# Statistics of the first layer norm issued after a group's matmuls, its squares held back

## The diff under test

The square of a chunk is no longer appended with its tail but kept in a list; the list is emptied after the whole group. The callback in the middle of a group is gone: the statistics of group g-1 are appended after all 8 chunks of group g, and behind them the squares of g. The normalization of a group is done in the next iteration, two chunks before each of the tails of oc 0 to 3; that of group 2, whose statistics come after the last group's matmuls, goes with that of group 3 into the steps between the gate/up chunks. No tail waits for a callback any more.

```diff
 # _wout_tail
-        tt(_sq_ap(oc), ybfp[:, oc * TG:(oc + 1) * TG],
-           ybfp[:, oc * TG:(oc + 1) * TG], ALU.mult, [r_ybfp[g % 2]],
-           [r_ysqc[oc]])
+        pending_sqs.append((oc, ybfp, g % 2))
...
 # wout_group, g > 0
-            held = []
             for oc in range(NCH):
                 wbf, wres = wout_slab(g, oc)
                 bank = WBANKS[wout_rr[0] % 6]
                 wout_rr[0] += 1
                 _wout_mm(g, oc, bank, wbf, wres, list(range(8)), True, True)
-                if oc < 3:
-                    held.append((oc, bank))
-                    if oc == 2:
-                        if mid_cb:
-                            mid_cb()
-                        for hoc, hbank in held:
-                            _wout_tail(g, hoc, hbank, ybfp)
-                        held = []
-                else:
-                    _wout_tail(g, oc, bank, ybfp)
-                    if oc in (4, 5):
-                        step_wout_norm()
-                        step_wout_norm()
+                if oc < 4:
+                    step_wout_norm()
+                _wout_tail(g, oc, bank, ybfp)
...
+    pending_sqs = []
...
-    def _mid_stats_wout():
+    def _flush_sqs():
+        while pending_sqs:
+            oc, ybfp_, gpar = pending_sqs.pop(0)
+            tt(_sq_ap(oc), ybfp_[:, oc * TG:(oc + 1) * TG],
+               ybfp_[:, oc * TG:(oc + 1) * TG], ALU.mult, [r_ybfp[gpar]],
+               [r_ysqc[oc]])
+
+    for g in range(NG):
+        wout_group(g)
         if prev_g[0] is not None:
             fn = ln1_group(prev_g[0])
-            prev_g[0] = None
-            for lo in range(0, NCH, 2):
-                wout_norm_stages.append(lambda fn=fn, lo=lo: fn(lo, lo + 2))
-
-    for g in range(NG):
-        wout_group(g, mid_cb=_mid_stats_wout)
+            if g < 3:
+                for lo in range(0, NCH, 2):
+                    wout_norm_stages.append(lambda fn=fn, lo=lo: fn(lo, lo + 2))
+            else:
+                pending_norm.append(fn)
+        _flush_sqs()
         prev_g[0] = g
```

More of the change, by code:

```diff
@@ L588, in ln_group @@
             for c in range(NCH):
-                tt(_sq_ap(c), bfap[:, c * TG:(c + 1) * TG], bfap[:, c * TG:(c + 1) * TG],
+                tt(_sq_ap(c), bfap[:, c * TG:(c + 1) * TG],
+                   bfap[:, c * TG:(c + 1) * TG],
                    ALU.mult, [bfres], [r_ysqc[c]])
@@ L599, in ln_group @@
         for c in range(NCH):
-            parts.append((lambda e, c=c, bs=bs: e.matmul(pb[bs], ones_ap, _sq_ap(c),
-                                                         start=(c == 0), stop=(c == NCH - 1)),
+            parts.append((lambda e, c=c, bs=bs: e.matmul(
+                              pb[bs], ones_ap, _sq_ap(c),
+                              start=(c == 0), stop=(c == NCH - 1)),
                           (r_ones, r_ysqc[c]), (r_pb[bs],)))
```

## The program it belongs to

```python
# attention-like part, q and v of x, mixed by a 3-level Haar transform
qkv = x @ W_qkv.T + b_qkv              # only q and v are used
prod = [cq[j]*wq[j] * (cv[j]*wv[j]) ..., cq[3]*cv[3]]   # wavelet bands
out = inverse_haar(prod) @ W_out.T + b_out
x = layernorm(x + out)                 # first layer norm: the change acts here
# feed-forward part, int8-valued weights, scale 1/127
h = silu(x @ w_gate.T) * (x @ w_up.T)  # 3072 hidden
x = layernorm(x + h @ w_down.T)        # mean and variance over 1024, eps 1e-5
```

## Where the time went without the edit

| | |
|---|---|
| median of 3 runs | 785.78 us (784.08 to 805.52) |
| profiled execution, own time | 786.28 us |
| its span, slowest core | 784.7 us |
| span by core | 779.6 to 784.7 us |
| granted TensorE clock by core | 0.961 to 0.970 |
| TensorE busy | 712.2 us (91%) |
| VectorE busy | 319.9 us (41%) |
| ScalarE busy | 195.2 us (25%) |

### One profiled run, no edit

How to read it: one execution, slowest core, us unless ns; L and a number is a source line. 1 busy time by engine, 2 the same in 40 slices (tenths; PEclk the granted TensorE clock), 3 DMA queues, 4 the chain that set the end, 5 groups by cost and what they waited for, 6 DMA issues and landing times.

```text
span 784.7 us, 9878 instructions; the slowest of 8 cores (779.6 to 784.7 us)
## 1 busy us (share of the span) xinstructions
PE 712.2 (91%) x3200; PEld 316.9 (40%) x3200; DVE 319.9 (41%) x524; ACT 195.2 (25%) x295; POOL 66.2 (8%) x115
## 2 busy tenths in 40 slices
PE   1699999886967999999999999999999999999980
PEld 0244444432423444444444444444444444444430
DVE  0248888757557521221221225433322211121546
ACT  1253434123322311111111232331111111123220
POOL 2011110000001011110110101001101111010000
PEclk9899999978879999999999999999999999999996
DMA  8934434243203122122252437223332225233512
GB/s 212 284 68 82 81 64 113 80 134 108 68 0 107 56 80 81 61 75 81 81 188 81 161 122 225 84 81 116 99 108 81 81 81 188 78 143 141 175 54 107
DMA packets 34513, 84.56 MB, mean 108 GB/s; under 512 B 4768, under 2 KB 4768, under 8 KB 33440
## 3 DMA queue, kind: packets, MB, share of 16 engines
q0 software_dynamic: 21696, 60.82, 26.1%
q1 hardware_dynamic: 12768, 23.11, 8.8%
HBM read 54.56 MB, written 10.49 MB: 83 GB/s over the span
## 4 chain that ended last, share of the span: by engine, by line
PE 82%; DVE 9%; DMA 4%; issue 2%; ACT 2%; SPq 0%; DVEq 0%; ACTq 0%; POOLq 0%
PE pb L781 42%; PE pb L814 21%; PE pb L367 11%; DVE t_sc L266 5%; DMA t_X<-x 4%; PE pb L594 3%; PE pb L600 2%; PE pb L517 1%; PE pb L427 1%; DVE t_fsc L266 1%; DVE t_ntmpbf L266 1%; DVE t_ntmp L266 1%; ACT t_sc L443 1%; DMA t_sc<-wgu 0%; DVE t_sc L285 0%
## 5 line engine op out<-in xcount | busy, mean ns | idle before, releaser
L781 PE MATMUL pb<-t_sc 128*128 128x512 bf16 x1536 | 333.6, 380 | 4.7 <-DMA t_sc<-wgu 4.7
L781 PEld LDWEIGHTS pb<-t_sc 128*128 128x128 bf16 x1536 | 150.6, 98 | 187.2 <-issue 7.1
L814 PE MATMUL pb<-t_h,t_mix 128*128 128x512 bf16 x768 | 166.4, 379 | 2.6 <-DVE t_h L795 2.6
L795 DVE TENSOR_TENSOR t_h<-pb,t_sg 128x512 bf16<-128x512 f32 x96 | 66.3, 691 | 232.2 <-PE pb L781 229.4
L790 ACT ACTIVATE t_sg<-pb 128x512 f32<-128x512 f32 x96 | 57.1, 597 | 254.0 <-PE pb L781 245.7
L814 PEld LDWEIGHTS pb<-t_h,t_mix 128*128 128x128 bf16 x768 | 75.0, 98 | 93.7 <-issue 3.6
L266 DVE TENSOR_TENSOR t_sc<-t_sc 128x512 bf16<-128x512 bf16 (+3 forms) x144 | 82.9, 576 | 55.3 <-ACT t_sc L834 28.6
L367 PE MATMUL pb<-t_sc 128*128 128x512 bf16 x448 | 97.0, 379 | 1.4 <-ACT t_sc L374 1.4
L760 POOL DMA_DIRECT2D t_sc<-wgu x48 | 33.8, 704 | 400.7 <-PE pb L781 290.9
L367 PEld LDWEIGHTS pb<-t_sc 128*128 128x128 bf16 x448 | 43.8, 98 | 54.5 <-issue 1.8
L517 PE MATMUL pb<-t_mix,t_sc 128*128 128x512 bf16 x256 | 57.8, 387 | 2.1 <-DVE t_mix L266 2.1
(11 more groups left out here) (44 smaller groups left out, 249.7 us busy)
## 6 DMA issues: line engine op xcount, KB each, us to landing
t_sc<-wgu POOLq DMA_DIRECT2D x48, 512.0 KB, 3.6
t_mix<-wd POOLq DMA_DIRECT2D x32, 768.0 KB, 4.1
t_sc<-wos SPq DMA_DIRECT2D x32, 256.0 KB, 3.3
t_X<-x SPq DMA_DIRECT2D x4, 1024.0 KB, 19.2
t_X<-x POOLq DMA_DIRECT2D x4, 1024.0 KB, 24.7
y<-t_X SPq DMA_DIRECT2D x8, 512.0 KB, 2.9
y<-t_fsc SPq DMA_DIRECT2D x8, 512.0 KB, 2.8
t_sc<-wq POOLq DMA_DIRECT2D x8, 256.0 KB, 4.5
```

Of the source, the lines that this page charges most:

```text
L781: lambda e, bank=bank, wsel=wsel, k=k, g=g, wgubf_ap=wgubf_ap: e.matmul(pb[bank], wgubf_ap[:, wsel * 1024 + 128 * k: wsel * 1024 + 128 * ( ...
L795: (lambda e, hsl=hsl, sgap=sgap, ubank=ubank: e.tensor_tensor(out=hsl, in0=pb[ubank], in1=sgap, op=ALU.mult), (r_pb[ubank], r_sg[pidx]), ( ...
L814: lambda e, bank=bank, hc=hc, gi=gi, wdbf_ap=wdbf_ap: e.matmul(pb[bank], wdbf_ap[:, 128 * hc:128 * (hc + 1)], h[:, hc * 1024 + gi * TG: hc ...
```

## Expected

Out-projection was taken as bound by VectorE and a handshake with TensorE; without it, VectorE's 9.7 us, group 1 to near 185, then 21.3 us each for two groups end at about 228 instead of 251.63: 24 us gained, 762 us, 80% range 754 to 769.

## Measured

New time over old: 0.9633, so faster.

| | before | changed |
|---|---|---|
| median of 8 runs | 786.44 us | 756.82 us |
| ratio of the comparison, 95% interval | | 0.9633 (0.9621 to 0.9646) |
| span of the profiled execution, slowest core | 784.7 us | 755.6 us |
| span by core | 779.6 to 784.7 us | 751.5 to 755.6 us |
| granted TensorE clock by core | 0.961 to 0.970 | 0.980 to 0.986 |

The account below looks back on a forecast made before the run.

Parts of the forecast that it names:

- The turn-taking and its removal: Out-projection stage: TensorE and VectorE take turns, TensorE waiting 18.1 us in three places, period 28.4 us; the change removes this.
- The clock: Out-projection stage: TensorE's clock was 0.84 of full speed in a stretch with waits; no separate gain given.
- VectorE alone then sets the pace: Out-projection stage after the change: VectorE needs 21.3 us a group in groups 2 and 3, last square at about 228 us.
- A new wait of some 8 us: End of the out-projection stage: TensorE waits some 8 us for the last group's squares, then runs slower for a while.
- The forecast gain of 24 us: Last group's statistics matmuls wait for the last square at about 228 us; before, they began at 251.63 us.
- free in the feed-forward part: Third group's normalization moves into the feed-forward part, where VectorE has room: 24.63 us busy of 84.9.
- The way to the slower side: Normalization before the adds delays evictions, TensorE stops for banks, third normalization slows feed-forward: 787 us; slower 0.02.

## Review

### Why the prediction was right, and where it was off

It forecast 762 us, 754 to 769, faster with 0.92; 756.82 us was measured. The main cause of the outcome is this: before the change, TensorE and VectorE waited for each other once in each group, because the statistics of a group (16 matmuls that average its sums and its squares) stood in the middle of the next one, and the evictions and adds of that one behind the reciprocal deviation made from them; now TensorE goes through the stage almost without a stop. For the same 297 matmuls it needed 98.8 us before and 69.0 us now. Of these 29.7 us, 19.1 are idle time that went, and 10.7 are the same matmuls at a granted clock of 1.00 instead of 0.83 (slowest core of each kernel; on one core seen in both it is 20.6 and 9.2).

- **The turn-taking and its removal.** Right. The wait for VectorE's sums went from 18.1 us to none, and TensorE's period from 28.4 to 17.3 us. With the statistics alone put back into the middle the kernel took 767.2 us, 10.3 more: ScalarE's Ln then waits 7.0 us for the variance ahead of the evictions, TensorE runs out of banks, and nothing covers the wait for the first gate/up weight slab. One detail was off: the prediction had the old waits end with the last square, but they ended with the last sum; the squares only stood between the sums.
- **The clock.** Named as a cost of the old waits, but absent from the sum, which was made of VectorE's durations alone. That the clock is a cost by itself was shown by filling the waits of the kernel before with useless matmuls: clock 0.96 instead of 0.83 over the stretch, 780.1 us instead of 786.5. Eight matmuls behind the 8.1 us wait took 3.4 us, half speed, 1.2 GHz of 2.4. The page "TensorE: Matmul & The Clock Gate" of the Trainium skill, section "HAM oscillation — how this bites in real kernels", describes this: a loop that lets TensorE wait between bursts pays a slow start at every burst. The traces here agree: on the slowest core eight matmuls took 3.4 us behind each of the three waits (3.4, 8.1 and 6.7 us).
- **"VectorE alone then sets the pace", at 21.3 us a group, with the last square at 228 us.** Right about who ends last, but only just. VectorE's period was 20.4 us, TensorE's 17.3, and on all eight cores TensorE waited for the last group's squares, 0.6 to 1.0 us. With 16 squares left out, 5.5 us of VectorE's work, that wait was gone and the stretch some 2 us shorter on most cores, but the whole took 756.2 us, no different beyond the noise: TensorE's own work ends almost as late. VectorE was also faster than the sum: eight squares in a row took 2.8 us, not 3.4, and the last square was done at 224.3 us.
- **"A new wait of some 8 us" for the last squares.** This is the term that was mis-sized: it measured 0.6 us. TensorE reached the last statistics at 219.7 us, as the forecast needs it (228 less 8). But VectorE was done 3.8 us sooner, at 224.3 us; the squares' statistics could begin behind the first of the eight squares, at 222.2 us, and not behind the last, 2.1 us more; and the other half of the statistics, those of the sums, need no squares and ran first, 1.9 us. The forecast gain of 24 us had all 16 matmuls begin at 228 us; the measured stretch shrank by 29.7. With the normalization of the third group put back into the stage this wait was 8.5 us and the kernel took 766.3 us, so moving that normalization out was worth 9.5 us. The prediction had it as free in the feed-forward part, and that was nearly so: from the second gate/up chunk to the end of the span it was 529.6 us before and 530.8 us with it.
- **Held-back squares.** The prediction gave them no share. By themselves, in the kernel before, they brought 13.2 us (773.4 us), because the sums can be contracted while the squares run. In the changed kernel they are worth 2.9 us (759.7 us with each square back behind its add). Neither number is "the share" of the squares: the parts of the change shorten one chain, and once one has made it nearly as short as TensorE's work, the next brings little.
- **The way to the slower side** (TensorE stops for banks, since the adds that free them stand behind the normalization) didn't happen: in the changed kernel TensorE waited for no eviction. It did, for 3.7 us, with the statistics in the middle.

So why 762 and not 757: the forecast had the last statistics run from 228 to 231.4 us, and they ended at 224.8, 6.6 us sooner. That is the 3.8 and the 2.1 us of above, and 0.8 us for the half of the matmuls that was done ahead; the feed-forward part gave 1.2 us back. These errors went the same way and did not cancel; the total stayed inside because the range was 15 us wide.

How the 29.6 us divide, in one order of steps: squares held back, 786.5 to 773.4 us; normalization deferred ahead of the adds and out of the stage, to 767.2 us; statistics moved to the group's end, to 756.8 us. Other orders give other parts. Not tried: the normalization's new place ahead of the adds by itself. With the statistics at the group's end it can't stand elsewhere, since the adds of a group overwrite the sum tile (one of two) that the normalization reads.

### What to carry to other kernels

Where a result of engine A is needed by engine B before A may go on, look at the queue of each engine between the two ends: independent work placed there (the next group's matmuls, the adds that lie ready, squares that half of the statistics don't need) turns a sum of durations into the larger of them. Price an idle stretch of TensorE with the slow matmuls behind it; here they were 9 to 11 of 29.7 us. And once two engines end close together, compare the two ends again, since the price of work is then not the same in both directions: some 7 us more for VectorE cost 9.5 us here, and 5.5 us less brought nothing clear of noise.

### What had not been expected of the hardware

- The same VectorE square of 128 x 512 bf16 costs 0.34 us when eight stand in a row with no wait on each other (2.76 us for eight, the last one in full), and 0.53 us between two adds, the first of which it depends on (an add and its square take 1.32 us, an add in a row of adds 0.79); the duration in the record is 0.42 us in both cases.
- Short waits of TensorE were not all alike. Behind a wait of 2.1 us ahead of the stage, 32 matmuls took about 8.7 us on seven of the eight cores of the kernel before and 7.07 us, full clock, on the eighth. In the changed kernel six cores were slow behind the same wait and one, the slowest of all, ran 40 matmuls in 8.79 us at full clock (the eighth was slow for 0.3 us only). Waits of 1.3 to 1.7 us for the first gate/up slab left the next 32 matmuls at 7.07 us on all eight cores of the changed kernel; behind 2.3 us for the same slab, on one core of the kernel without the squares of two groups, they took 8.75 us.
